# Second layer norm: statistics from ScalarE's accumulator, both normalisations on GpSimd, low weight parts one slot earlier

## The chip, the core and the metric

The kernel runs on one core of a Trainium2 chip. The core has five engines, each with an instruction queue of its own that runs in program order: TensorE (PE; its weight loads are shown apart as PEld), VectorE (DVE), ScalarE (ACT), GpSimd (POOL) and SyncE (SP), which issues most transfers here. Queues meet only at semaphores. The metric is the device time of one execution in microseconds; lower is better.

## What is computed

Input x is 4 batches of 1024 rows of 256 numbers. A gated cross attention over 77 context rows, with 16 heads of width 16 and only the 64 largest scores of each row kept, is followed by a gated feed-forward part that is a small recurrent network.

```
x = x + tanh(g_xattn) * xattn(layernorm(x), ctx, top 64 of 77 scores)     # wq, wk, wv, wo with biases
y = layernorm(x)                                                          # the second norm, over 256 columns
# over the batch as 4 steps, rows as independent lanes:
f = sigmoid(y_t wf + c uf + bf);  i = sigmoid(y_t wi + c ui + bi);  g = tanh(y_t wc + c uc + bc)
c = f*c + i*g
out = x + tanh(g_ffn) * tanh(y wo + c_final uo + bo)
```

A layer norm subtracts the row's mean and divides by the square root of its variance plus 1e-5.

## The kernel before

The 4096 rows are 32 tiles of 128 rows, one row per partition. A loop of 17 steps `i`, each with two slots u = 0 and u = 1, runs in every engine's queue (`pipeline`, and one function `slot(i, u)` per engine). Slot t = 2i + u works on tile t and its neighbours: VectorE searches tile t's scores, TensorE and ScalarE take tile t-1 through softmax and the value product, tile t-2 gets its residual and its second norm, tiles t+1 to t+8 are prepared. Each step i also passes one pair of tiles, k = i-2, through the recurrent gates. An even and the odd slot behind it are called a pair of slots below; they share the work on one pair of tiles.

The order within a slot is the order of the statements in the engine's `slot` function; there is no scheduler. What matters here:

- VectorE (line 630 on): `largest` (MAX8, line 621) and `take_out` (MATCH_REPLACE8 with its MATCH_VALUE_LOAD, line 627) drop the 13 least scores of 77 in two rounds. Between them stand the first norm's statistics of tile t+8 (bn_stats 545, bn_aggr 550; until tile 31 is reached in slot 23), the second norm's of tile t-2 (651, 656), which wait for the residual (`x2_in`), the row minimum `negmin` of tile t+1 (662), which waits for its raw scores, and `rden`, one over the softmax sum of tile t-1 (676), which waits for `ctxs`. The first MAX8 of a slot waits for `neg_in`.
- GpSimd (line 425 on), in an odd slot: residual of tile t-2 (416), two bias additions (410), the first norm's inverse deviation (398, 400, 403, 405), the second norm's (352, 355, 357), `from_least` of tile t+1 (421, it raises `neg_in` for VectorE), `divide` of tile t-1 (370, it makes `ctxn` for TensorE), one gate operation (466). In an even slot: residual, three operations on the recurrent state (473, 435, 481), the second norm's inverse deviation, `from_least`, `divide`, two operations on the forget gate (489, 492) and the state's low part (500).
- ScalarE (line 865 on): first `attn`, the scaled copy of the attention's result out of PSUM (872), then the absolute value of `kept` (877), for which TensorE's transposes wait (1078); later both normalisations as one activation with the row's scale and bias each: `xhat` of tile t+4 (762) and `yhat` of tile t-2 (929).
- TensorE (line 1170 on): transposes of `kept` (1078), gate products (1116), softmax times values (1220), the transpose of `ctxn` (1241), the output projection (1262), whose result is `attn`, scores (1165), transposes of `xhat` (1057) and `yhat` (1124).

The gate weights are split once into a high part (`weights_high`, ScalarE, all eight at the end of slot 1) and a low part (`weights_low`, GpSimd, line 363: four in slot 2 and four in slot 3, in both ahead of `from_least`).

Of the kernel before, what the change touches and what calls it, by code (L numbers as in the profile page):

```python
# [37 lines left out]
P = 128  # L38
# [93 lines left out]
def build(nc, x, ctxT, mask, w_attn, w_ffn, cols, brows, gates, out):  # L132
    x_rows = x.rearrange("b n d -> (b n) d")
    out_rows = out.rearrange("b n d -> (b n) d")
    with ExitStack() as stack:
# [35 lines left out]
        nm1, nm2 = sb("nm1", [P, T]), sb("nm2", [P, 1])  # L171
        warm = sb("warm", [P, 4 * P], BF16)
        st2, mv2, ve2, rs2 = sb("st2", [P, 6]), sb("mv2", [P, 2]), sb("ve2", [P, 1]), sb("rs2", [P, 1])
# [66 lines left out]
        xhat_in, xT_ps, xT_in = sem("xhat_in"), sem("xT_ps"), sem("xT_in")  # L240
# [70 lines left out]
        def _(pool):  # L311
# [37 lines left out]
            def inverse_deviation(t, mv, ve, rs, nm, var_in, eps_in, rs_in, rstd, applied):  # L349

                hold(pool, held, var_in, t + 1)
                nc.gpsimd.tensor_scalar(ve[:], mv[:, 1:2], EPS, None, ALU.add).then_inc(eps_in, 1)
                at_least(pool, eps_in, t + 1)
                at_least(pool, applied, t)
                nc.gpsimd.tensor_tensor(rs[:], ve[:], minus_half[:], ALU.pow).then_inc(rs_in, 1)
                hold(pool, held, rs_in, t + 1)
                nc.gpsimd.tensor_scalar(nm[:], mv[:, 0:1], rs[:], -1.0, ALU.mult, ALU.mult).then_inc(rstd, 1)
# [36 lines left out]
            def first_deviations(n):  # L394

                lo, hi = LN1_GROUPS[n]
                pool.wait_ge(ln1_var, hi)
                nc.gpsimd.tensor_scalar(ve1[:, lo:hi], mv1[:, lo:hi, 1], EPS, None, ALU.add).then_inc(ln1_eps, 1)
                pool.wait_ge(ln1_eps, n + 1)
                nc.gpsimd.tensor_tensor(rs1[:, lo:hi], ve1[:, lo:hi], minus_half[:].broadcast_to([P, hi - lo]),  # L400
                                        ALU.pow).then_inc(rs1_in, 1)
                pool.wait_ge(rs1_in, n + 1)
                nc.gpsimd.tensor_tensor(nm1[:, lo:hi], mv1[:, lo:hi, 0], rs1[:, lo:hi], ALU.mult).then_inc(ln1_nm, 1)
                pool.wait_ge(ln1_nm, n + 1)
                nc.gpsimd.tensor_scalar(nm1[:, lo:hi], nm1[:, lo:hi], -1.0, None, ALU.mult).then_inc(rstd1, 1)

            def add_bias(s):

                pool.wait_ge(xhat_in, s + 1)
# [15 lines left out]
            def slot(i, u):  # L425
                t = 2 * i + u
                if there(t - 2):
                    residual(t - 2)
                if u == 0:
# [9 lines left out]
                else:  # L439
                    for s in (t + 2, t + 3):  # L440
# [14 lines left out]
                if t == 0:  # L455
                    set_up_state()
# [82 lines left out]
        def _(dve):  # L539
# [90 lines left out]
            def slot(i, u):  # L630
# [16 lines left out]
                if there(t - 2):  # L647
                    s = t - 2
                    hold(dve, held, x2_in, s + 1)
                    hold(dve, held, rstd2, s)  # L650
                    nc.vector.bn_stats(st2[:], xres[:, bass.ds(s, 1), :]).then_inc(ln2_stat, 1)  # L651
                if there(t):
                    take_out(neg, top1, u, range(BEFORE_STATS, BEFORE_STATS + 3))
                if there(t - 2):
                    hold(dve, held, ln2_stat, t - 1)
                    nc.vector.bn_aggr(mv2[:], st2[:]).then_inc(ln2_var, 1)
# [87 lines left out]
        def _(act):  # L744
# [13 lines left out]
            def normalise(s):  # L758
# [4 lines left out]
                                     bias=nm1[:, s:s + 1], scale=rs1[:, s:s + 1]).then_inc(xhat_in, 1)  # L763
# [591 lines left out]
```

## Time and profile before

| | us |
|---|---|
| median of 3 runs | 510.05 (507.96 to 510.55) |
| profiled execution, its time | 507.35 |
| its span on the core | 505.6 |
| VectorE busy | 469.3 (93%) |
| TensorE busy | 454.3 (90%) |
| GpSimd busy | 344.5 (68%) |
| ScalarE busy | 314.3 (62%) |

The profiled execution is one of several, and its time is its span and 1.75 us around it. The page of the profile gives busy times, the span in 40 slices, the chain of work that ended last and the costliest groups; the timeline view gives single instructions with the idle time ahead of them and what ended it. Busy time alone says little here, since matmuls are pipelined and overlapping spans count once; where an instruction's real cost is wanted, the distance from its start to the next instruction's start is the better measure.

### The profile page before, as it was taken

Reading aid. Unit: us, or ns where it says so; the run is one execution under the profiler, and the core shown is the slowest. Engines: PE = TensorE matmul, PEld = TensorE weight load, DVE = VectorE, ACT = ScalarE, POOL = GpSimd, SP = SyncE. Lnnn points to the kernel's source line nnn. Section 1 sums busy time; section 2 is a strip of 40 time slices with the busy share of each in tenths; the row PEclk is TensorE's granted clock in tenths of the full one; section 3 lists DMA queues with packets and bytes.
Section 4 is the critical chain, followed back from the end, with each engine's and each line's share of the span. In section 5 each row is a group of like instructions: output and inputs, shape, how many; then the busy total and the mean of one; then the engine's idle time right before and its main releaser. Section 6 shows DMA issues by size and latency. Waiting matters only on the chain.

```text
span 505.6 us, 12120 instructions
## 1 busy us (share of the span) xinstructions
PE 454.3 (90%) x3269; PEld 391.1 (77%) x3269; DVE 469.3 (93%) x3387; ACT 314.3 (62%) x666; POOL 344.5 (68%) x449
## 2 busy tenths in 40 slices
PE   7887738999999999999999999999999999699960
PEld 4555537898988888889888888888888989698860
DVE  5799988999999999999999999999999999974766
ACT  3675545666767667575767676666676766546442
POOL 6942794767786868585867767676867666627654
PEclk9955878999999999999999999999999999889995
DMA  8920000000000000000000000000000000000224
GB/s 282 297 66 0 1 2 0 2 3 2 2 1 3 2 2 0 2 3 2 1 3 2 2 2 1 1 3 3 1 2 3 1 1 2 2 1 1 85 84 166
DMA packets 12883, 13.06 MB, mean 26 GB/s; under 512 B 1168, under 2 KB 12688, under 8 KB 12816
## 3 DMA queue, kind: packets, MB, share of 16 engines
q1 hardware_dynamic: 12384, 12.25, 7.6%
q8 instruction: 26, 0.43, 0.4%
q14 instruction: 41, 0.34, 0.2%
q10 hardware_dynamic: 432, 0.05, 0.1%
HBM read 8.10 MB, written 4.19 MB: 24 GB/s over the span
## 4 chain that ended last, share of the span: by engine, by line
DVE 76%; PE 11%; POOL 6%; issue 3%; ACT 2%; DMA 1%; SPq 0%; DVEq 0%; ACTq 0%; POOLq 0%
DVE top L621 24%; DVE neg L627 18%; DVE kept L627 18%; DVE negmin L662 7%; PE g_ps L1116 3%; POOL wfl L363 2%; DVE xres L713 2%; DVE st L651 2%; DVE st L545 1%; PE c_ps L1220 1%; PE o_ps L1262 1%; PE s_ps L1116 1%; POOL neg L421 1%; PE pt_ps L1078 1%; DVE rden L676 1%
## 5 line engine op out<-in xcount | busy, mean ns | idle before, releaser
L621 DVE MAX8 top<-neg 128x8 f32<-128x77 f32 x1024 | 149.8, 220 | 1.6 <-POOL neg L421 1.5
L627 DVE MATCH_REPLACE8 neg<-top,neg 128x77 f32<-128x77 f32 x512 | 107.5, 220 | 0.0
L627 DVE MATCH_REPLACE8 kept<-top,neg 128x77 f32<-128x77 f32 x512 | 106.9, 220 | 0.1
L421 POOL TENSOR_TENSOR neg<-neg,negmin 128x1232 f32<-128x1232 f32 x31 | 69.8, 2252 | 49.4 <-DVE negmin L662 49.4
L1220 PE MATMUL c_ps<-vbd,probT 128*128 128x51 f32 (+2 forms) x640 | 77.1, 278 | 0.0
L1220 PEld LDWEIGHTS c_ps<-vbd,probT 128*128 128x128 f32 (+1 forms) x640 | 76.0, 196 | 0.4
L815 ACT ACTIVATE probT<-pt_ps,escale 128x512 f32<-128x512 f32 x64 | 44.4, 698 | 34.6 <-PE pt_ps L1078 34.6
L1078 PE MATMUL pt_ps<-ident,kept 128*128 128x128 f32 x320 | 49.0, 285 | 10.8 <-ACT kept L877 7.9
L416 POOL TENSOR_TENSOR xres<-xres,attn 128x256 f32<-128x256 f32 x32 | 23.6, 736 | 48.7 <-ACT attn L872 48.5
L1165 PE MATMUL s_ps<-kbd,qT 64*128 64x154 f32 (+2 forms) x320 | 55.7, 402 | 0.0
L942 ACT ACTIVATE ctxnT<-o_ps 128x256 f32<-128x256 f32 x32 | 12.3, 384 | 67.9 <-PE o_ps L1241 67.9
L1078 PEld LDWEIGHTS pt_ps<-ident,kept 128*128 128x128 f32 x320 | 35.3, 142 | 18.6 <-ACT kept L877 12.1
L1165 PEld LDWEIGHTS s_ps<-kbd,qT 64*128 64x128 f32 (+1 forms) x320 | 33.9, 194 | 19.9 <-issue 14.9
L662 DVE TENSOR_REDUCE negmin<-neg 128x16 f32<-128x1232 f32 x31 | 44.1, 1422 | 0.0
L877 ACT ACTIVATE kept<-kept 128x1232 f32<-128x1232 f32 x32 | 39.1, 1222 | 2.8 <-DVE kept L627 2.8
L1116 PE MATMUL g_ps<-state_h,wfh 128*128 128x256 f32 x172 | 39.4, 311 | 0.0
L627 DVE MATCH_VALUE_LOAD neg<-top,neg 128x8 f32 x512 | 39.0, 76 | 0.3
L627 DVE MATCH_VALUE_LOAD kept<-top,neg 128x8 f32 x512 | 38.5, 75 | 0.0
L1262 PE MATMUL o_ps<-wa,ctxnT 128*128 128x256 f32 x128 | 36.5, 410 | 1.4 <-ACT ctxnT L942 1.3
L1116 PE MATMUL g_ps<-yTl,wfh 128*128 128x256 f32 x172 | 35.5, 289 | 0.0
L1116 PE MATMUL g_ps<-state_h,wfl 128*128 128x256 f32 x172 | 35.0, 285 | 0.0
L1116 PE MATMUL g_ps<-state_l,wfh 128*128 128x256 f32 x172 | 34.8, 284 | 0.0
(180 smaller groups left out, 1173.4 us busy)
## 6 DMA issues: line engine op xcount, KB each, us to landing
xres<-x_dram SPq DMA_DIRECT2D x16, 256.0 KB, 4.7
out_dram<-xres SPq DMA_DIRECT2D x16, 256.0 KB, 2.2
hpre<-w_ffn_dram SPq DMA_DIRECT2D x1, 2048.0 KB, 12.3
hpre<-w_attn_dram SPq DMA_DIRECT2D x2, 256.0 KB, 4.2
brow<-brows_dram SPq DMA_DIRECT2D x1, 384.0 KB, 6.0
hpre<-ctxT_dram SPq DMA_DIRECT2D x1, 308.0 KB, 3.6
wa<-w_attn_dram SPq DMA_DIRECT2D x1, 256.0 KB, 4.5
wa<-w_attn_dram SPq DMA_DIRECT2D x8, 32.0 KB, 5.2
```

Of the source, the lines that this page charges most:

```text
L416: nc.gpsimd.tensor_tensor(xres[:, s], xres[:, s], attn[:], ALU.add).then_inc(x2_in, 1)
L421: nc.gpsimd.tensor_tensor(neg[:, v], neg[:, v], negmin[:, v].rearrange("p (h o) -> p h o", o=1) .broadcast_to([P, H, NK]), ALU.add).then_i ...
L621: done = nc.vector.max(top[:, h], neg[:, u, h])
L627: done = nc.vector.match_replace(dst[:, u, h], top[:, h], neg[:, u, h], -BIG)
L662: nc.vector.tensor_reduce(negmin[:, v], neg[:, v], AX.X, ALU.min, negate=True).then_inc(min_in, 1)
L815: nc.scalar.activation(probT[:, v, 4 * g:4 * g + 4].rearrange("p c n -> p (c n)"), bank[:], ACT.Exp, scale=escale[:, bass.ds(b, 1)]).then_ ...
L877: nc.scalar.activation(kept[:, v], kept[:, v], ACT.Abs).then_inc(mag_in, 1)
L1078: last = nc.tensor.transpose(pt_ps[(u + g) % 2][0:rows(c), (c % 4) * P:(c % 4 + 1) * P], kept[:, 1 - u].rearrange("p h n -> p (h n)") [:, ...
L1116: last = mm(dst, a, b, start=start and n == 0, stop=stop and n == len(terms) - 1, **checks)
L1165: last = mm(s_ps[:, a, o * NK:(o + n) * NK], qT[r0:r1, m, v], kbd[r0:r1, (i + 1) // IB, c:c + n, :].rearrange("p h n -> p (h n)"), start=F ...
L1220: last = mm(c_ps[:, h0 * (DH + 1):(h0 + nh) * (DH + 1)], probT[0:rows(c), v, c], vbd[0:rows(c), bass.ds(b, 1), c, 0:nh * (DH + 1)] .rearra ...
L1262: last = mm(o_ps[:, D:2 * D], ctxnT[:, v, m], wa[:, 1, m, :], start=(m == 0), stop=(m == KD - 1))
```

## The change

The second norm's mean and variance no longer come from VectorE. ScalarE's `attn` copy also sums its output along the row (`attn_sum`); GpSimd turns that into the negative mean `nmean2`, with the mean of x known from the first norm and the mean of the added bias in `mean_b`. A second ScalarE activation squares x minus the mean and sums the squares (`sq2`; its elementwise output goes to `yhat` and is overwritten). GpSimd makes the inverse deviation of that and writes `yhat` itself with one tensor_scalar (add, multiply) with two [128,1] operands. `xhat` of tiles 4 and up is written by GpSimd in the same manner (subtract, multiply); ScalarE's activation for it stays for the first four tiles. The first norm's two operations for the scale-times-mean term go for all but the first tiles, and one for `mean_b` comes.

The order on GpSimd changes: in an even slot the second norm stands behind the forget gate, at the slot's end; the state's low part moves from the even slot's end into the odd slot, behind the residual. The low weight parts move to slot 1, four ahead of `from_least` and four behind `divide`; the high parts to the end of slot 0 and into slot 1.

```diff
+            def negative_mean(s):
+                at_least(pool, attn_in, s + 1)
+                at_least(pool, rstd2, s - 1)
+                pool.wait_ge(mean_b_in, ln1_group(s) + 1)
+                nc.gpsimd.tensor_scalar(nmean2[:, s % 2:s % 2 + 1], attn_sum[:, s % 2:s % 2 + 1], -1.0 / D,
+                                        mean_b[:, s:s + 1], ALU.mult, ALU.subtract).then_inc(nmean2_in, 1)
+            def second_norm(s):
+                pool.wait_ge(sq2_in, s + 1)
+                nc.gpsimd.tensor_scalar(ve2[:], sq2[:, s % 2:s % 2 + 1], 1.0 / D, EPS, ALU.mult, ALU.add
+                                        ).then_inc(ln2_eps, 1)
+                pool.wait_ge(ln2_eps, s + 1)
+                nc.gpsimd.tensor_tensor(rs2[:], ve2[:], minus_half[:], ALU.pow).then_inc(rs2_in, 1)
+                pool.wait_ge(rs2_in, s + 1)
+                at_least(pool, yT_ps, s // 2)
+                nc.gpsimd.tensor_scalar(yhat[:, s % 2], xres[:, s], nmean2[:, s % 2:s % 2 + 1], rs2[:],
+                                        ALU.add, ALU.mult).then_inc(rstd2, 1)
+            def first_norm(s):
+                at_least(pool, xT_ps, s - 1)
+                pool.wait_ge(rstd1, ln1_group(s) + 1)
+                nc.gpsimd.tensor_scalar(xhat[:, s % 2], xres[:, s], mv1[:, s, 0:1], rs1[:, s:s + 1],
+                                        ALU.subtract, ALU.mult).then_inc(xhat_in, 1)
...
                 if there(t - 2):
                     residual(t - 2)
+                    negative_mean(t - 2)
...
                 else:
+                    if there(i - 1, IT):
+                        state_low(i - 1)
                     for s in (t + 2, t + 3):
                         if there(s):
                             add_bias(s)
                     if t + 5 in range(AHEAD, T):
                         first_deviations(ln1_group(t + 5))
-                if there(t - 2):
-                    inverse_deviation(t - 2, mv2, ve2, rs2, nm2, ln2_var, ln2_eps, rs2_in, rstd2, yhat_in)
-                if t == 2:
+                        biased_means(ln1_group(t + 5))
+                    if there(t - 2):
+                        second_norm(t - 2)
+                if there(t + 4):
+                    first_norm(t + 4)
+                if t == 1:
                     weights_low(range(4))
-                if t == 3:
-                    weights_low(range(4, 8))
                 if there(t + 1):
                     from_least(t + 1, 1 - u)
                 if there(t - 1):
                     divide(t - 1, 1 - u)
+                if t == 1:
+                    weights_low(range(4, 8))
...
-                if u == 0 and there(i - 1, IT):
-                    state_low(i - 1)
+                if u == 0 and there(t - 2):
+                    second_norm(t - 2)
...
+            def squares(s):
+                act.wait_ge(x2_in, s + 1)
+                act.wait_ge(nmean2_in, s + 1)
+                at_least(act, ln2_eps, s - 1)
+                at_least(act, yT_ps, s // 2)
+                nc.scalar.activation(yhat[:, s % 2], xres[:, s], ACT.Square, bias=nmean2[:, s % 2:s % 2 + 1],
+                                     accum_out=sq2[:, s % 2:s % 2 + 1]).then_inc(sq2_in, 1)
...
-                    nc.scalar.activation(attn[:], o_ps[:, D:2 * D], ACT.Copy, scale=tg[:, 0:1]).then_inc(attn_in, 1)
+                    at_least(act, nmean2_in, s - 1)
+                    nc.scalar.activation(attn[:], o_ps[:, D:2 * D], ACT.Copy, scale=tg[:, 0:1],
+                                         accum_out=attn_sum[:, s % 2:s % 2 + 1]).then_inc(attn_in, 1)
...
-                if t == 1:
-                    weights_high(range(8))
+                    weights_high(range(4))
```

On VectorE the rows of one slot, from its first MAX8 to the second round, are before (`neg` and `kept` are the score buffers, `st` and `mv` the statistics):

```order
L621 MAX top1<-neg 128x8 x15
L545 BN_STATS st1<-xres 128x6 [waits ln1_var,x_in1]
L627 MATCH_REPLACE neg<-top1,neg 128x77 [waits top1_in]
L627 MATCH_REPLACE neg<-top1,neg 128x77 x3
L550 BN_AGGR mv1<-st1 128x2 [waits ln1_stat]
L651 BN_STATS st2<-xres 128x6 [waits rstd2,x2_in]
L627 MATCH_REPLACE neg<-top1,neg 128x77 x3
L656 BN_AGGR mv2<-st2 128x2 [waits ln2_stat]
L627 MATCH_REPLACE neg<-top1,neg 128x77 x9
L662 TENSOR_REDUCE negmin<-neg 128x16 [waits raw_in]
```

and after:

```order
L664 MAX top1<-neg 128x8 x15
L588 BN_STATS st1<-xres 128x6 [waits ln1_var,x_in2]
L670 MATCH_REPLACE neg<-top1,neg 128x77 [waits top1_in]
L670 MATCH_REPLACE neg<-top1,neg 128x77 x3
L593 BN_AGGR mv1<-st1 128x2 [waits ln1_stat]
L670 MATCH_REPLACE neg<-top1,neg 128x77 x12
L697 TENSOR_REDUCE negmin<-neg 128x16 [waits raw_in]
```

The second pair of statistics and the queue's waits for the residual are gone; nothing else moved.

On GpSimd the rows of an odd slot, from the end of the even slot ahead of it to its `divide`, are before:

```order
L492 TENSOR_TENSOR gate_in<-gate_in,state 128x512 [waits f_in]
L500 TENSOR_TENSOR state_l<-state,state_h 128x512 [waits state_h_in]
L416 TENSOR_TENSOR xres<-xres,attn 128x256 [waits attn_in,biased]
L410 TENSOR_TENSOR xres<-xres,tgbo 128x256 [waits xhat_in] x2
L398 TENSOR_SCALAR ve1<-mv1 128x2 [waits ln1_var]
L400 TENSOR_TENSOR rs1<-ve1,minus_half 128x2 [waits ln1_eps]
L403 TENSOR_TENSOR nm1<-mv1,rs1 128x2 [waits rs1_in]
L405 TENSOR_SCALAR nm1<-nm1 128x2 [waits ln1_nm]
L352 TENSOR_SCALAR ve2<-mv2 128x1 [waits ln2_var]
L355 TENSOR_TENSOR rs2<-ve2,minus_half 128x1 [waits yhat_in,ln2_eps]
L357 TENSOR_SCALAR nm2<-mv2,rs2 128x1 [waits rs2_in]
L421 TENSOR_TENSOR neg<-neg,negmin 128x1232 [waits min_in]
```

and after, from the same place (the even slot's second norm stands ahead of the residual, its three rows are like those of the odd slot):

```order
L451 TENSOR_TENSOR xres<-xres,attn 128x256 [waits attn_in,biased]
L356 TENSOR_SCALAR nmean2<-attn_sum,mean_b 128x1 [waits mean_b_in,rstd2,attn_in]
L543 TENSOR_TENSOR state_l<-state,state_h 128x512 [waits state_h_in]
L445 TENSOR_TENSOR xres<-xres,tgbo 128x256 [waits xhat_in] x2
L417 TENSOR_SCALAR ve1<-mv1 128x2 [waits ln1_var]
L428 TENSOR_TENSOR rs1<-ve1,minus_half 128x2 [waits ln1_eps]
L436 TENSOR_SCALAR mean_b<-mv1,tb 128x2 [waits tb_in,ln1_var]
L362 TENSOR_SCALAR ve2<-sq2 128x1 [waits sq2_in]
L365 TENSOR_TENSOR rs2<-ve2,minus_half 128x1 [waits ln2_eps]
L368 TENSOR_SCALAR yhat<-xres,nmean2,rs2 128x256 [waits yT_ps,rs2_in]
L375 TENSOR_SCALAR xhat<-xres,mv1,rs1 128x256 [waits rstd1,xT_ps]
L456 TENSOR_TENSOR neg<-neg,negmin 128x1232 [waits min_in]
```

Three 128x256 normalisations of a pair of slots now stand between the forget gate and the odd slot's `from_least`; the fourth, the even slot's `xhat`, stands ahead of that slot's own `from_least`.

## Rows read from the trace of the kernel before

**Rows 1.** The page: busy times by engine, and the chain that ended last.
```profile
PE 454.3 (90%) x3269; PEld 391.1 (77%) x3269; DVE 469.3 (93%) x3387; ACT 314.3 (62%) x666; POOL 344.5 (68%) x449
...
DVE 76%; PE 11%; POOL 6%; issue 3%; ACT 2%; DMA 1%; SPq 0%; DVEq 0%; ACTq 0%; POOLq 0%
```
**Rows 2.** Timeline of VectorE: start us, us, line, instruction, idle time ahead and its releaser.
```profile
50.29 0.43 DVE L651 BATCH_NORM_STATS2 st<-xres 128x6 f32<-128x256 f32 x1 [0.51 <-POOL xres L416]
64.11 0.43 DVE L651 BATCH_NORM_STATS2 st<-xres 128x6 f32<-128x256 f32 x1 [0.31 <-POOL xres L416]
75.67 2.34 DVE L621 MAX8 top<-neg 128x8 f32<-128x77 f32 x16 [1.54 <-POOL neg L421]
81.66 0.43 DVE L651 BATCH_NORM_STATS2 st<-xres 128x6 f32<-128x256 f32 x1 [2.41 <-POOL xres L416]
95.27 0.40 DVE L651 BATCH_NORM_STATS2 st<-xres 128x6 f32<-128x256 f32 x1
...
336.68 0.38 DVE L651 BATCH_NORM_STATS2 st<-xres 128x6 f32<-128x256 f32 x1
...
441.81 0.42 DVE L651 BATCH_NORM_STATS2 st<-xres 128x6 f32<-128x256 f32 x1
...
468.50 0.43 DVE L651 BATCH_NORM_STATS2 st<-xres 128x6 f32<-128x256 f32 x1 [6.61 <-POOL xres L416]
```
**Rows 3.** Timeline of VectorE within slot 16, around both second-norm instructions.
```profile
242.88 0.38 DVE L651 BATCH_NORM_STATS2 st<-xres 128x6 f32<-128x256 f32 x1
243.19 0.06 DVE L627 MATCH_VALUE_LOAD neg<-top,neg 128x8 f32 x1
...
243.80 0.16 DVE L656 BATCH_NORM_AGGREGATE mv<-st 128x2 f32<-128x6 f32 x1
243.89 0.05 DVE L627 MATCH_VALUE_LOAD neg<-top,neg 128x8 f32 x1
```
**Rows 4.** Timeline of TensorE: transposes of kept and of ctxn in odd slots.
```profile
120.78 0.66 PE L1078 MATMUL pt_ps<-ident,kept 128*128 128x128 f32 x4 [0.24 <-ACT kept L877]
146.94 0.66 PE L1078 MATMUL pt_ps<-ident,kept 128*128 128x128 f32 x4 [0.24 <-ACT kept L877]
...
263.89 0.41 PE L1241 MATMUL o_ps<-ident,ctxn 128*128 128x128 f32 x2 [0.36 <-POOL ctxn L370]
```
**Rows 5.** Timeline of GpSimd from the forget gate of slot 16 to the divide of slot 17.
```profile
250.32 0.62 POOL L489 TENSOR_SCALAR gate_in<-gate_in 128x512 f32<-128x512 f32 x1
...
256.81 0.20 POOL L403 TENSOR_TENSOR nm<-mv,rs 128x2 f32<-128x2 f32 x1
...
257.45 0.22 POOL L352 TENSOR_SCALAR ve<-mv 128x1 f32<-128x1 f32 x1
...
258.44 0.27 POOL L357 TENSOR_SCALAR nm<-mv,rs 128x1 f32<-128x1 f32 x1
260.64 2.25 POOL L421 TENSOR_TENSOR neg<-neg,negmin 128x1232 f32<-128x1232 f32 x1 [1.93 <-DVE negmin L662]
263.12 0.62 POOL L370 TENSOR_TENSOR ctxn<-ctxs,rden 128x256 f32<-128x256 f32 x1 [0.23 <-DVE rden L676]
```
**Rows 6.** Groups by line and shape, GpSimd: busy us, mean ns of one, idle before.
```profile
L489 POOL TENSOR_SCALAR gate_in<-gate_in 128x512 f32<-128x512 f32 x16 | 10.2, 639 | 7.1 <-ACT gate_in L834 7.1
L357 POOL TENSOR_SCALAR nm<-mv,rs 128x1 f32<-128x1 f32 x32 | 9.1, 285 | 3.3
```
**Rows 7.** Timeline of VectorE and GpSimd at 19 us, ahead of slot 0.
```profile
19.09 1.18 DVE L585 TENSOR_TENSOR neg<-neg,negmin 128x462 f32<-128x462 f32 x2
19.26 1.74 POOL L523 TENSOR_SCALAR tgbo<-brow,tg 128x256 f32<-128x256 f32 x1
```
**Rows 8.** Groups by line and shape, ScalarE.
```profile
L872 ACT ACTIVATE attn<-o_ps,tg 128x256 f32<-128x256 f32 x32 | 15.2, 474 | 20.5 <-PE o_ps L1262 20.4
L988 ACT ACTIVATE tg<-gcol 128x2 f32<-128x2 f32 x1 | 0.2, 205 | 0.0
```
**Rows 9.** Timeline of GpSimd in slot 3.
```profile
68.49 4.94 POOL L363 TENSOR_TENSOR wfl<-hpre,wfh 128x512 fp32r<-128x512 f32 x4
```

More of the change, by code:

```diff
@@ L399, in first_deviations, with biased_means @@
                 pool.wait_ge(ln1_eps, n + 1)
[L400 to L405, printed above, removed]
+                if n < 2:
+                    nc.gpsimd.tensor_tensor(rs1[:, lo:hi], ve1[:, lo:hi], minus_half[:].broadcast_to([P, hi - lo]),
+                                            ALU.pow).then_inc(rs1_in, 1)
+                    pool.wait_ge(rs1_in, n + 1)
+                    nc.gpsimd.tensor_tensor(nm1[:, lo:hi], mv1[:, lo:hi, 0], rs1[:, lo:hi], ALU.mult
+                                            ).then_inc(ln1_nm, 1)
+                    pool.wait_ge(ln1_nm, n + 1)
+                    nc.gpsimd.tensor_scalar(nm1[:, lo:hi], nm1[:, lo:hi], -1.0, None, ALU.mult).then_inc(rstd1, 1)
+                else:
+                    nc.gpsimd.tensor_tensor(rs1[:, lo:hi], ve1[:, lo:hi], minus_half[:].broadcast_to([P, hi - lo]),
+                                            ALU.pow).then_inc(rstd1, 1)
+            def biased_means(n):
+                lo, hi = LN1_GROUPS[n]
+                pool.wait_ge(ln1_var, hi)
+                pool.wait_ge(tb_in, 1)
+                nc.gpsimd.tensor_scalar(mean_b[:, lo:hi], mv1[:, lo:hi, 0], tb[:], None, ALU.add
+                                        ).then_inc(mean_b_in, 1)
             def add_bias(s):
-                pool.wait_ge(xhat_in, s + 1)
+                if s < 4:
+                    pool.wait_ge(xhat0_in, s + 1)
+                else:
+                    pool.wait_ge(xhat_in, s - 3)
                 nc.gpsimd.tensor_tensor(xres[:, s], xres[:, s], tgbo[:], ALU.add).then_inc(biased, 1)
@@ L454, in slot @@
                     divide(t - 1, 1 - u)
+                if t == 1:
+                    weights_low(range(4, 8))
                 if t == 0:
+                    for n in range(3):
+                        biased_means(n)
                     set_up_state()
@@ L914, in slot @@
                     exps(i, u, (0,))
+                if u == 1 and there(t - 2):
+                    squares(t - 2)
                 if u == 0 and there(k - 1, IT):
@@ L921, in slot @@
                     gate(k, 1)
-                if there(t + 4):
-                    normalise(t + 4)
+                if u == 0 and there(t - 2):
+                    squares(t - 2)
+                if t == 1:
+                    weights_high(range(4, 8))
                 context(t - 1)
-                if there(t - 2):
-                    s = t - 2
-                    at_least(act, yT_ps, i - 1)
-                    hold(act, held, rstd2, s + 1)
-                    nc.scalar.activation(yhat[:, u:u + 1], xres[:, bass.ds(s, 1), :], ACT.Identity,
-                                         bias=nm2[:], scale=rs2[:]).then_inc(yhat_in, 1)
                 if u == 0 and there(i - 1, IT):
@@ L960, in slot @@
                     values(range(KC))
-                if t == 1:
-                    weights_high(range(8))
+                    weights_high(range(4))
+                    act.wait_ge(pool_set, 14)
+                    nc.scalar.activation(yhat[:, 0], tgbo[:], ACT.Copy, scale=1.0 / D, accum_out=tb[:]).then_inc(tb_in, 1)
                 if u == 1 and slot_is(i, IT - 1):
```

35 lines of the change are left out of this document (12 added, 23 removed).

## The prediction

> **What bounds the kernel now.** I read the busy times and the chain that ended last [rows 1], then VectorE's timeline slot by slot, then the other three engines at the places where they meet it. VectorE carries 76% of the chain; TensorE, second in the chain, is busy almost as long. VectorE's second-norm statistics are a good clock, since they run once per slot: from 95.27 to 336.68 (18 slots) a slot takes 13.41 us, from 336.68 to 441.81 (8 slots, in which the first norm's statistics have ended) 13.14 us [rows 2]. In neither stretch does the timeline show a wait of VectorE, while ahead of 95.27 four rows do: 0.51, 0.31, 1.54 and 2.41 us. So the loop has a start that stalls, a steady part at VectorE's pace, and a tail.
>
> TensorE is close behind in the steady part. It waits in an odd slot for the absolute value of `kept` (0.24) and for `ctxn` (0.36) [rows 4]. Between 120.78 and 146.94 it took a whole pair of slots in 26.16 us [rows 4], while VectorE's pair took 26.82. I take 26.1 to 26.2 as the pair that TensorE, with its in-order waits, can do now.
>
> **The change, part by part.**
>
> VectorE's saving. From the start of the second-norm bn_stats to the next instruction is 0.31 us, from bn_aggr 0.09 [rows 3]: 0.40 per slot. With VectorE alone a pair becomes 26.82 - 0.80 = 26.02, and a late one 26.28 - 0.80 = 25.48.
>
> What TensorE gives back. A pair at 26.02 is below TensorE's 26.16. The new accumulator output lengthens `attn`, which stands ahead of the absolute value in ScalarE's queue, and TensorE already waits for that. No row shows an accumulator; the bounds are 0 and the smallest activation, 205 ns against 474 of `attn` now [rows 8]. I take 0.1 us, in the middle since neither row is nearer, and only in the odd slot where the wait is. So TensorE's pair is 26.2, and that sets the pace: 9 early pairs (18 slots) gain 0.6 each, 5.4 us, and 4 late pairs gain 0.1 each, 0.4 us. At 0 the pair is 26.1 (1.3 us more over 13 pairs), at 0.2 it is 26.3 (1.3 us less, late pairs then 0).
>
> ScalarE itself. It loses two normalisations per slot and gains one square with a bias, priced like `attn` at about 0.5; it was 62% busy [rows 1], and the square stands where it waits for TensorE. Cost nothing; if the cover were gone, at most that 0.5 in a slot.
>
> GpSimd, the open price. Call X the time of one 128x256 tensor_scalar with [128,1] operands. Low end: 285 ns for one column with such an operand, plus 0.69 ns per column, from 639 ns at 512 columns with immediates [rows 6], is 0.46. High end: 1.74 us, the only row of this form and size [rows 7]. But that one lay beside two VectorE additions from 19.09 to 20.27 [rows 7], and ended 0.73 after them; if it stood still beside them, X is about 0.73. I take 0.47: the immediate form streams the same data at a known rate, was timed 16 times, and the other row is a single one in a disturbed place.
>
> The Trainium skill speaks to both readings. GPSIMD Engine Reference, 4.1 Engine selection, calls elementwise work with two inputs on GpSimd about twice as slow as on VectorE and that with one input roughly line rate; by it X is near the low end. SBUF — State Buffer, Who interferes with whom, says that a VectorE instruction with two SBUF inputs contends with a GpSimd instruction that reads SBUF; by it the 1.74 in [rows 7] is mostly a wait. Against the pages stands the 0.73 left over; with it for X the sum comes out as the first rival's.
>
> What X does. In the stretch from the forget gate to the odd slot's divide GpSimd now runs from 250.32 to 258.71 and then waits 1.93 for `negmin` [rows 5]. After: 8.39 us, less 0.64 (two operations of the first norm, 256.81 to 257.45), less 0.27 for `nm`, plus 0.28 for `nmean2` (as `nm`) and 0.30 for `mean_b` (an estimate: two such small operations took 0.64 above), plus 0.99 for the even slot's deviation (257.45 to 258.44) and three X: 9.05 + 3X. `from_least` can start at 259.37 + 3X: with 0.47 at 260.78, against 260.64 now. To fit a pair that is 0.6 shorter the stretch must start about 0.5 earlier; it can, because the divide ahead of it waits for VectorE's `rden` (0.23) [rows 5], and VectorE is then ahead. So up to about X = 0.53 GpSimd hides behind TensorE, and each 0.1 beyond costs 0.3 per pair: the pair is 26.2 + 3(X - 0.53). Behind a late divide stand `ctxn`, TensorE's transposes of it, `attn` and all of the next slot. `second_norm` also waits for the squares; these come after the residual and have the state's low part and the bias additions (over 2.5 us) as cover.
>
> The start. The weights' low parts (4.94 us for four [rows 9]) stood ahead of `from_least` in slots 2 and 3 and held up VectorE there. In slot 1 GpSimd has time for them, since VectorE needs that slot's `from_least` only at its end; the four behind divide end before the next `negmin`. So slots 2 to 5, which took 95.27 - 50.29 = 44.98 plus the 0.51 ahead of it, go at VectorE's own pace, three slots of 13.0: 39.0. That is 6.5 less; 0.3 I give back, since the divide of slot 1 comes later and delays TensorE. Gain 6.2, bounds 4 and 7. The high weight parts fit ScalarE's idle time at the end of slot 0.
>
> The tail. VectorE's 6.61 at 468.50 [rows 2] is no prize: the chain goes on through the residual, and where bn_stats, bn_aggr and ScalarE's `yhat` stood there are now `nmean2`, a square and GpSimd's `yhat`. Taken as 0, bounds -1 and +1.
>
> Sum: 5.4 + 0.4 + 6.2 + 0 = 12.0. The profiled execution had 507.35 with 1.75 around its span; it would have 495.35. Its time lies 2.7 below the median of the runs shown, 510.05, so the median I predict is **498.0**.
>
> **The rivals.**
>
> GpSimd at X = 0.73 (the remainder in [rows 7]): the pair is 26.8, the early pairs gain nothing, and slots 2 to 5 lose 2 x 0.6. Gain 5.0 + 0.4 = 5.4, time 504.6. For it: the remainder. Against it: the immediate form's rate.
>
> GpSimd becomes the bound, X of 0.9 and more (slower than before): at 0.9 the pair is 27.3, 9 pairs lose 4.5, the start gains 4.0 and the late pairs 0.4, so the sum is about 0; from there on it is slower. At 1.0 the pair is 27.6 and the time about 513.5; at 1.74 the pair is 29.8, the 9 early pairs lose 27 and the time is near 538. For it: the only row of that form, and a busy odd slot. Against it: the neighbour that row had. The Trainium skill's GPSIMD page, 8. Key points, calls VectorE structurally about twice as fast for elementwise work; that would be this rival, and no row before shows it for a one-input form undisturbed.
>
> TensorE's pair does not shrink: `kept` waits longer for `attn`, or `ctxn` comes no earlier, and the steady part gains 0. Gain 6.2, time 503.8. For it: the two waits in [rows 4] are tied to ScalarE and GpSimd, not to the removed statistics. Against it: the pair of 26.16.
>
> VectorE stays the pace at 26.02 and 25.48, with a better tail: gain 7.2 + 3.2 + 6.2 + 1, time 492.5. Against it: TensorE's own pair.
>
> **How the numbers follow.** Forecast 0.40 (its own range, from the bounds on the start, tail and accumulator, 494 to 503), X near 0.73 0.20 (500 to 509), GpSimd bound 0.30 (510 to 538), TensorE unmoved 0.07, VectorE's pace 0.03. The range from 492.5 to 517 leaves out only the upper half of the GpSimd case and a little below, some 0.18. A measurement of this kernel can tell about 0.5% from no change, so faster is below 507.5 and slower above 512.6. Faster: 0.39 + 0.12 + 0.04 + 0.03 = 0.58. Same: 0.01 + 0.07 + 0.03 + 0.04 = 0.15, from the edges of the forecast, the second case, the fourth and the third. Slower: 0.27, nearly all of the GpSimd case and mishaps of others.
>
> **What would show it.** In the profile after: the means of GpSimd's two 128x256 tensor_scalar groups (0.47 or not) decide most. If right, VectorE's slot is about 13.1 by the first norm's bn_stats, TensorE's waits for `ctxn` in odd slots stay below 0.4 each, VectorE has no wait for `neg` in slots 2 to 5, and `rden` or `negmin` show small waits, TensorE's share. Wrong if `ctxn` has a wait of 1 us or more in odd slots (GpSimd), if the wait for `kept` grows past 0.4 (accumulator), or if slots 1 and 2 show new stalls (weights).

## The result and the profile after

The changed kernel takes 514.55 us (median of 4 runs, 513.81 to 516.38), the kernel before 509.0 beside it (4 runs, 507.90 to 510.55): a ratio of 1.0112, 95% interval 1.0067 to 1.0157. It is 1.1% slower. The forecast was 498.0, so the direction was wrong; of the rivals it is the second, GpSimd as the bound ("At 1.0 the pair is 27.6 and the time about 513.5"), and the time lies inside the range. That it lies so near to this rival's time is luck: the pair came out at 27.16, and the start, where that rival has a gain of 4.0, lost 3.3.

The profiled execution had 513.81 with a span of 512.1. Where its 6.5 us over the span of before (505.6) lie is read from VectorE's first-norm statistics, which run once per slot until slot 23. The timeline of VectorE, kernel before (start us, us, engine, line, instruction), at slots 0, 5 and 23:

```profile
22.57 0.40 DVE L545 BATCH_NORM_STATS2 st<-xres 128x6 f32<-128x256 f32 x1
...
94.03 0.42 DVE L545 BATCH_NORM_STATS2 st<-xres 128x6 f32<-128x256 f32 x1
...
335.45 0.40 DVE L545 BATCH_NORM_STATS2 st<-xres 128x6 f32<-128x256 f32 x1
```

and of the changed kernel, at slots 0 to 5 and 23:

```profile
23.25 0.41 DVE L588 BATCH_NORM_STATS2 st<-xres 128x6 f32<-128x256 f32 x1
36.15 0.41 DVE L588 BATCH_NORM_STATS2 st<-xres 128x6 f32<-128x256 f32 x1
54.02 0.41 DVE L588 BATCH_NORM_STATS2 st<-xres 128x6 f32<-128x256 f32 x1
68.68 0.41 DVE L588 BATCH_NORM_STATS2 st<-xres 128x6 f32<-128x256 f32 x1
81.68 0.41 DVE L588 BATCH_NORM_STATS2 st<-xres 128x6 f32<-128x256 f32 x1
97.96 0.41 DVE L588 BATCH_NORM_STATS2 st<-xres 128x6 f32<-128x256 f32 x1
...
342.43 0.41 DVE L588 BATCH_NORM_STATS2 st<-xres 128x6 f32<-128x256 f32 x1
```

| us of the profiled executions | before | forecast | after |
|---|---|---|---|
| up to slot 0 | 22.57 | 22.57 | 23.25 |
| slots 0 to 4 | 71.46 | 65.3 | 74.71 |
| slots 5 to 22 (9 pairs) | 241.42 (26.82 a pair) | 236.0 (26.2) | 244.47 (27.16) |
| slot 23 to the end | 170.15 | 169.7 | 169.67 |

So two terms failed clearly: the steady pair, 0.34 longer in place of 0.6 shorter, and the start, 3.3 longer in place of 6.2 shorter. The last row fits the forecast only as a sum. VectorE's `negmin` of slots 24 and 30 divides it; kernel before, then the changed kernel:

```profile
352.68 1.42 DVE L662 TENSOR_REDUCE negmin<-neg 128x16 f32<-128x1232 f32 x1
431.55 1.42 DVE L662 TENSOR_REDUCE negmin<-neg 128x16 f32<-128x1232 f32 x1
```

```profile
359.84 1.44 DVE L697 TENSOR_REDUCE negmin<-neg 128x16 f32<-128x1232 f32 x1 [0.61 <-ACT neg L951]
439.72 1.43 DVE L697 TENSOR_REDUCE negmin<-neg 128x16 f32<-128x1232 f32 x1
```

These three late pairs took 78.87 before and take 79.88 now, 1.0 longer; what is left to the end of the span took 74.05 and takes 72.38, 1.7 shorter. (Slot 0 begins between 22.5 and 27.2 in the profiles of this study; stretches are therefore counted from slot 0.)

The groups by line and shape of the changed kernel (busy us, mean ns of one, idle before) show the price X that the forecast left open. There are two of them:

```profile
L375 POOL TENSOR_SCALAR xhat<-xres,mv,rs 128x256 f32<-128x256 f32 x28 | 34.7, 1241 | 0.0
L368 POOL TENSOR_SCALAR yhat<-xres,nmean,rs 128x256 f32<-128x256 f32 x32 | 18.0, 562 | 3.4
```

`yhat` (add, multiply) takes 562 ns, 0.09 us above the 0.47 that was taken; `xhat` (subtract, multiply), the same tile and the same kinds of operands, 1241 ns. The same view shows ScalarE's accumulator as an instruction of its own behind the copy:

```profile
L917 ACT ACTIVATE attn<-o_ps,tg 128x256 f32<-128x256 f32 x32 | 15.2, 474 | 22.2 <-issue 16.6 <-PE o_ps L1310 5.6
L917 ACT ACTIVATION_READ_ACCUMULATOR attn<-o_ps,tg 128x1 f32 x32 | 6.2, 193 | 0.0
```

The timeline of GpSimd from the forget gate to the odd slot's divide, the stretch of [rows 5]:

```profile
229.96 0.62 POOL L532 TENSOR_SCALAR gate_in<-gate_in 128x512 f32<-128x512 f32 x1 [0.99 <-ACT gate_in L878]
...
237.26 0.24 POOL L417 TENSOR_SCALAR ve<-mv 128x2 f32<-128x2 f32 x1
...
238.69 0.19 POOL L362 TENSOR_SCALAR ve<-sq 128x1 f32<-128x1 f32 x1
...
240.16 1.24 POOL L375 TENSOR_SCALAR xhat<-xres,mv,rs 128x256 f32<-128x256 f32 x1
241.37 2.25 POOL L456 TENSOR_TENSOR neg<-neg,negmin 128x1232 f32<-128x1232 f32 x1
243.58 0.62 POOL L389 TENSOR_TENSOR ctxn<-ctxs,rden 128x256 f32<-128x256 f32 x1
```

Before, `from_least` (L421) stood 1.93 us idle for `negmin` in this stretch [rows 5]; now it starts without a wait, 11.41 us behind the forget gate. The forecast's sum was 9.05 + 3X; with two X of 0.56 and one of 1.24 that is 11.41. That GpSimd's stretch sets the pace now is the reading that experiments 2 and 10 test; TensorE's waits fit it. Its timeline in the same pair, the two rows with a wait (of before: [rows 4]):

```profile
234.37 0.66 PE L1126 MATMUL pt_ps<-ident,kept 128*128 128x128 f32 x4 [0.32 <-ACT kept L923]
...
244.34 0.41 PE L1289 MATMUL o_ps<-ident,ctxn 128*128 128x128 f32 x2 [0.71 <-POOL ctxn L389]
```

The wait for `ctxn` rose from 0.36 to 0.71, that for `kept` from 0.24 to 0.32. VectorE, 93% busy before [rows 1] and 90% now, waits for the others: the waits of the changed kernel on VectorE (us in total, times, longest) begin with

```profile
DVE negmin L697 <- ACT neg L951: 9.8, 14, 2.7
DVE rden L711 <- ACT ctxs L890: 9.4, 24, 2.2
```

In the start, GpSimd's and TensorE's waits name what is late. GpSimd, then TensorE, changed kernel:

```profile
POOL mean_b L436 <- ACT yhat L1007: 8.1, 1, 8.1
```

```profile
PE pt_ps L1105 <- POOL xhat L375: 3.5, 1, 3.5
```

Both occur in slot 0. TensorE's transposes of `xhat` of tile 4 stand ahead of the value rows in its queue, and that `xhat` now comes from GpSimd, behind three bias additions and the ones of the value matrix. ScalarE's bias sum `tb` (L1007) follows the value rows and, since the weights were moved, four high parts (2.18 us), GpSimd's first biased means wait for it, and behind those stand the state, two bias additions, another `xhat`, the low weight parts, and only then `from_least` and the divide of slot 1:

```profile
39.75 2.28 POOL L409 COPY state<-col 128x512 f32<-128x512 f32 x4
41.99 1.41 POOL L445 TENSOR_TENSOR xres<-xres,tgbo 128x256 f32<-128x256 f32 x2
43.39 1.23 POOL L375 TENSOR_SCALAR xhat<-xres,mv,rs 128x256 f32<-128x256 f32 x1
44.59 4.94 POOL L382 TENSOR_TENSOR wfl<-hpre,wfh 128x512 fp32r<-128x512 f32 x4
49.48 2.24 POOL L456 TENSOR_TENSOR neg<-neg,negmin 128x1232 f32<-128x1232 f32 x1
51.69 0.62 POOL L389 TENSOR_TENSOR ctxn<-ctxs,rden 128x256 f32<-128x256 f32 x1
```

Slot 1 took 17.87 us (36.15 to 54.02) instead of the 13.0 that the forecast put there.

### The profile page after: what moved, and what is told of

Same layout as the page of the kernel before. It is cut to its first block and busy times, and to the rows that moved or that the text cites. A ratio compares the mean times of both kernels' runs of the same rounds, so it can differ in the third digit from the quotient of the medians.

```text
span 512.1 us, 12190 instructions
## 1 busy us (share of the span) xinstructions
PE 453.7 (89%) x3269; PEld 392.0 (77%) x3269; DVE 461.5 (90%) x3323; ACT 304.0 (59%) x704; POOL 393.1 (77%) x498
## 5 line engine op out<-in xcount | busy, mean ns | idle before, releaser
L670 DVE MATCH_VALUE_LOAD neg<-top,neg 128x8 f32 x512 | 41.5, 81 | 0.3
L670 DVE MATCH_VALUE_LOAD kept<-top,neg 128x8 f32 x512 | 39.8, 78 | 0.0
L375 POOL TENSOR_SCALAR xhat<-xres,mv,rs 128x256 f32<-128x256 f32 x28 | 34.7, 1241 | 0.0
L1164 PE MATMUL g_ps<-yTh,wfl 128*128 128x256 f32 x172 | 34.5, 281 | 0.0
```

The costliest lines, as they stand in the source:

```text
L375: nc.gpsimd.tensor_scalar(xhat[:, s % 2], xres[:, s], mv1[:, s, 0:1], rs1[:, s:s + 1], ALU.subtract, ALU.mult).then_inc(xhat_in, 1)
L670: done = nc.vector.match_replace(dst[:, u, h], top[:, h], neg[:, u, h], -BIG)
L1164: last = mm(dst, a, b, start=start and n == 0, stop=stop and n == len(terms) - 1, **checks)
```

## The experiments

Theories: **A**, the first norm's form on GpSimd, 1.24 us, lengthens the stretch and so the pair. **B**, the start is lost through the work put on GpSimd in slots 0 and 1; in one version of it through the low weight parts, in another through `xhat` of the first tiles. **D**, rival to A: TensorE, or the accumulator's read ahead of `kept`, sets the pair. In what follows "0 to 5" is the time from slot 0 to slot 5, "pair" the ninth part of slots 5 to 22, both read as above. Ratios are to the kernel before, run beside each group of experiments, with 95% intervals. The code shown leaves out waits and semaphore counts in places, and its comments are put in here.

**1. The forms by themselves** (forms), behind the changed kernel's last work on GpSimd:

```diff
+            for rep in range(3):
+                nc.gpsimd.tensor_scalar(o, x, m, r, ALU.add, ALU.mult)        # L588
+                nc.gpsimd.tensor_scalar(o, x, m, r, ALU.subtract, ALU.mult)   # L590
+                nc.gpsimd.tensor_scalar(o, x, mv, rv, ALU.add, ALU.mult)      # L592
+                nc.gpsimd.tensor_scalar(o, x, mv, rv, ALU.subtract, ALU.mult) # L594
+                nc.gpsimd.tensor_scalar(o, x, rv, m, ALU.mult, ALU.add)       # L596
+                nc.gpsimd.tensor_scalar(o, x, r, None, ALU.mult)              # L598
+                nc.gpsimd.tensor_scalar(o, x, m, None, ALU.subtract)          # L600
+                nc.gpsimd.tensor_scalar(o, x, 0.3, 0.7, ALU.subtract, ALU.mult) # L602
+                nc.gpsimd.tensor_scalar(o, x, r, m, ALU.mult, ALU.subtract)   # L604
```

> The changed kernel, with 27 further GpSimd instructions of 128x256 behind its last work, nine forms three times each, that write a buffer which nobody reads any more; VectorE has then nothing beside them. It prices the forms by themselves. If the slow instruction is slow for its first operation, every form that begins with subtract takes about 1.24 us, with either pair of row operands, and add then multiply 0.56 with either. If it is slow for the operand mean (a column of a buffer with two values per tile), the two forms with that operand take 1.24 and the others 0.56. If it was contention with VectorE, all take about 0.56. Multiply alone by a row operand should come out near 1.8 if the profile's one row of that form (1.85) was undisturbed, and near 0.5 if it was.

Timeline of GpSimd in that kernel, the two first rows of the first round and the whole second round:

```profile
503.86 1.49 POOL L588 TENSOR_SCALAR xhat<-xhat,nmean,rs 128x256 f32<-128x256 f32 x1
505.45 2.06 POOL L590 TENSOR_SCALAR xhat<-xhat,nmean,rs 128x256 f32<-128x256 f32 x1
...
514.79 0.55 POOL L588 TENSOR_SCALAR xhat<-xhat,nmean,rs 128x256 f32<-128x256 f32 x1
515.44 1.23 POOL L590 TENSOR_SCALAR xhat<-xhat,nmean,rs 128x256 f32<-128x256 f32 x1
516.77 0.56 POOL L592 TENSOR_SCALAR xhat<-xhat,mv,rs 128x256 f32<-128x256 f32 x1
517.42 1.22 POOL L594 TENSOR_SCALAR xhat<-xhat,mv,rs 128x256 f32<-128x256 f32 x1
518.74 0.55 POOL L596 TENSOR_SCALAR xhat<-xhat,rs,nmean 128x256 f32<-128x256 f32 x1
519.39 0.93 POOL L598 TENSOR_SCALAR xhat<-xhat,rs 128x256 f32<-128x256 f32 x1
520.42 0.92 POOL L600 TENSOR_SCALAR xhat<-xhat,nmean 128x256 f32<-128x256 f32 x1
521.43 1.07 POOL L602 TENSOR_SCALAR xhat<-xhat 128x256 f32<-128x256 f32 x1
522.60 1.22 POOL L604 TENSOR_SCALAR xhat<-xhat,rs,nmean 128x256 f32<-128x256 f32 x1
```

Here `m` and `r` are the row operands of `yhat`, `mv` and `rv` those of `xhat`. It is the operations. Add with multiply, in either order and with either pair of operands, takes 0.55 to 0.56; a subtraction in either place 1.22 to 1.23 with row operands and 1.07 with immediates; a multiply or a subtract alone 0.92 to 0.93, more than add and multiply fused. The operand `mv` makes no difference. And the first two rows, which lay beside VectorE's last work, cost 0.94 and 0.83 more than the same rows later; VectorE's timeline there (start us, us) is

```profile
499.33 8.03 DVE L774 SCALAR_TENSOR_TENSOR xres<-hpre,tg,xres 128x512 f32<-128x512 f32 x7
```

**2. The quick operation in its place** (x_add):

```diff
-                                        ALU.subtract, ALU.mult).then_inc(xhat_in, 1)
+                                        ALU.add, ALU.mult).then_inc(xhat_in, 1)
```

> The changed kernel with add in place of subtract as the first operation of the first norm's normalisation on GpSimd, so the mean is added where it should be taken away; all work and all waits stay. Theory A (the normalisation's 1.24 us on GpSimd sets the odd slot and with it the pair): if add takes 0.56, the stretch in GpSimd from the forget gate to the divide is 0.68 shorter, 9 pairs gain 0.6 to 0.7 each, and the time is 508 to 509. If add takes 1.24 as well, the time stays at 514. Theory D (TensorE or ScalarE's accumulator sets the pair): no change, 513 to 515, even if add is quick.

502.52 us, ratio 0.9862 (0.9783 to 0.9940); `xhat` took 555 ns, the pair 26.48, 0 to 5 took 70.68. One operation, the same work, and the kernel is faster than before instead of slower: theory A. The stretch is 0.68 shorter by the two prices, and the pair became 0.68 shorter. The gain was larger than the expected 508 to 509, because 4.0 of the 10.1 us of span came in slots 0 to 4, where the expectation counted nothing; the pairs gave 6.2, as expected.

**3. The first norm's normalisation back on ScalarE** (xhat_scalar):

```diff
-                if there(t + 4):
-                    first_norm(t + 4)          # GpSimd
...
+                if there(t + 4):
+                    normalise(t + 4)           # ScalarE, ahead of context
```

> The changed kernel with the first norm's normalisation of all tiles on ScalarE, as in the kernel before; the second norm's stays on GpSimd. GpSimd loses 1.24 per slot and gets back two small operations per pair (0.44). Theory A: the odd stretch is 0.8 shorter, 9 early pairs gain 0.7 to 0.8, about 7 us, and the start gains 2 to 3 since tile 4 no longer waits behind GpSimd's bias additions: 503 to 507. Theory D (ScalarE's longer queue or TensorE): the normalisation adds about 0.5 to ScalarE in each slot, so 514 or slower.

501.75 us, ratio 0.9828 (0.9763 to 0.9894), a little better than theory A's 503 to 507; pair 26.43, 0 to 5 took 67.34, with slots 1 to 3 at 13.01, 12.99 and 13.01. ScalarE's longer queue cost nothing that shows.

**4. and 5. The weights' place**, once undone in the changed kernel (weights_back) and once done alone in the kernel before (before_weights). The edit of before_weights on GpSimd; the high parts on ScalarE move with it, and weights_back is the reverse:

```diff
-                if t == 2:
+                if t == 1:
                     weights_low(range(4))
-                if t == 3:
-                    weights_low(range(4, 8))
...
+                if t == 1:                     # behind divide
+                    weights_low(range(4, 8))
```

> The changed kernel with the gate weights' high and low parts where they were before: high parts at the end of slot 1, low parts four in slot 2 and four in slot 3, all ahead of the search's subtraction. Theory B (the start lost time because the low parts in slot 1 hold up the divide and the next subtraction): slot 5 begins up to 4 us earlier, 510 to 512. Rival (the start's loss is the first norm of tile 4 and the biased means on GpSimd, and the weights' move did bring the gain that was forecast): 516 to 520, since slots 2 and 3 get their stalls back.

> The kernel before with only the weights moved as the change moves them: high parts at the end of slot 0 and in slot 1, low parts four ahead of the search's subtraction in slot 1 and four behind its divide. Nothing else is changed. The forecast's term for the start: slots 2 to 5 without the stalls of 1.54 and 2.41 us, a gain of 4 to 6 and the steady part at 26.8 per pair as before: 503 to 505. Rival (the move costs in slot 1 what it saves in slots 2 and 3, because the divide and the subtraction there stand behind the low parts): 508 to 512.

Undone, 516.68 us, ratio 1.0115 (1.0075 to 1.0154): no gain, 0 to 5 took 74.50, the stall only moved, to slot 3 (18.94 us). Done alone, 505.17, a little over the expected range, ratio 0.9859 (0.9798 to 0.9921): 0 to 5 took 66.09, 5.4 less than before, the pair stayed at 26.81. So in the kernel before the weights' move is worth 5.4, inside the forecast's bounds of 4 and 7; in the changed kernel it is worth nothing that shows: 0 to 5 takes 74.71 with it and 74.50 without. The version of theory B that blamed it falls.

**6. Only the start mended** (start8):

```diff
-                if there(t + 4):
+                if t + 4 in range(8, T):
                     first_norm(t + 4)          # GpSimd
...
+                if t + 4 < 8:
+                    normalise(t + 4)           # ScalarE
```

> The changed kernel with tiles 4 to 7 of the first norm normalised by ScalarE, so that GpSimd has none of that in slots 0 to 3; the slow subtracting form stays for the other tiles, and the weights stay where the change puts them. Theory B (the start's loss comes from the first norm on GpSimd in slots 0 and 1, the steady part's from the form's 1.24 us): from slot 0 to slot 5 it takes 66 to 67.5 us, 7 to 9 less than the 74.7 of the changed kernel, the pair stays at 27.1 to 27.2, time 506 to 508. Rival (the biased means and the low parts in slot 1 hold the start up as well): 71 and more, time 510 to 513.

508.22 us, a little over the expected range, ratio 0.9964 (0.9933 to 0.9996); 0 to 5 took 66.71, the pair stayed at 27.10. The biased means and the low parts are where they were, slots 1 to 3 go at 13.01, 13.00 and 13.00, and GpSimd's wait for `tb` is 2.5 instead of 8.1. The start was lost through `xhat` of the first tiles on GpSimd. The split between start and pairs is clean.

**7. and 8. Theory D**, both on the version with the first norm on ScalarE: without the copy's accumulator (no_sum), and with `kept` ahead of the copy in odd slots (abs_first):

```diff
-                    nc.scalar.activation(attn[:], o_ps[:, D:2 * D], ACT.Copy, scale=tg[:, 0:1],
-                                         accum_out=attn_sum[:, s % 2:s % 2 + 1]).then_inc(attn_in, 1)
+                    nc.scalar.activation(attn[:], o_ps[:, D:2 * D], ACT.Copy, scale=tg[:, 0:1]).then_inc(attn_in, 1)
```

```diff
+                if u == 1 and there(t - 1):    # moved ahead of attn
+                    at_least(act, kept_in, s + 1)
+                    nc.scalar.activation(kept[:, v], kept[:, v], ACT.Abs).then_inc(mag_in, 1)
```

> The version with the first norm's normalisation on ScalarE, without the accumulator on the copy of the attention's result: the row sum stays zero, so the second norm uses a wrong mean; everything else is as it was. It prices the accumulator of that copy. The forecast took 0.1 us in odd slots, with 0 and 0.2 as bounds. If the accumulator's read (0.19) delays the absolute value behind it by 0.1, TensorE's wait for kept falls from 0.33 to about 0.23 and the pair from 26.43 to 26.3; if the read costs its full 0.19, to 26.2; if it costs nothing, 26.43 stays.

> The version with the first norm's normalisation on ScalarE, in which a pair took 26.43 us, with one more edit: in odd slots ScalarE takes the absolute value of kept ahead of the copy of the attention's result, so the copy and its accumulator no longer stand before it. Theory D (TensorE's pair, with its wait of 0.33 for kept in odd slots, sets the pace, and VectorE waits for it at rden): the wait goes and the pair falls to about 26.1, VectorE's own, 13 pairs gain up to 0.3 each, time 498 to 500. Rival (the copy, now 0.6 later, holds up the residual, the squares and TensorE's next output in the same banks): the pair stays or grows, 502 to 506.

Without the accumulator (one run, 499.35 us) the pair stayed at 26.45, against 26.43 with it, where 26.3 was expected. TensorE's two waits in its timeline say why:

```profile
250.10 0.66 PE L1120 MATMUL pt_ps<-ident,kept 128*128 128x128 f32 x4 [0.23 <-ACT kept L918]
...
259.51 0.41 PE L1283 MATMUL o_ps<-ident,ctxn 128*128 128x128 f32 x2 [0.24 <-POOL ctxn L390]
```

The wait for `kept` fell by the expected 0.1 (from 0.33), and the gap ahead of the transposes of `ctxn` rose by as much (from 0.13): GpSimd's stretch, still there, took it. With `kept` first the kernel took 504.12, ratio 0.9856 (0.9798 to 0.9915); the wait for `kept` was gone, but the pair grew to 26.83, the rival's outcome: the later copy made GpSimd's residual wait 0.28 inside the stretch, and TensorE's wait for `ctxn` became 0.90. Theory D falls for these versions; what lies inside GpSimd's stretch decides even without `xhat` there.

**9. The quick form with the right sign, and the start mended** as in 6 (fast_form), with the negative mean from one small operation per pair:

```diff
+                    nc.gpsimd.tensor_scalar(nm1[:, lo:hi], mv1[:, lo:hi, 0], -1.0, None, ALU.mult)
...
-                nc.gpsimd.tensor_scalar(xhat[:, s % 2], xres[:, s], mv1[:, s, 0:1], rs1[:, s:s + 1],
-                                        ALU.subtract, ALU.mult)
+                nc.gpsimd.tensor_scalar(xhat[:, s % 2], xres[:, s], nm1[:, s:s + 1], rs1[:, s:s + 1],
+                                        ALU.add, ALU.mult)
```

> The changed kernel with two edits: the first norm's normalisation on GpSimd adds the negative mean and multiplies (the form that took 0.56 us) in place of subtracting and multiplying (1.22 to 1.24), with one small operation per pair for the negative mean; and tiles 4 to 7 are normalised by ScalarE, so that GpSimd is free of it in slots 0 to 3. Theory A and B together: GpSimd's odd stretch is 0.68 - 0.25 = 0.4 shorter than in the changed kernel and hidden, the pair is 26.4 to 26.5, the start goes at 13.0 per slot in slots 1 to 3 as it did with ScalarE's normalisation: 501 to 503. If the start's loss is elsewhere (the biased means or the low parts in slot 1), 506 to 509.

500.77 us, ratio 0.9775 (0.9720 to 0.9831); 0 to 5 took 65.73, the pair 26.59, a little over the expected 26.4 to 26.5.

**10. The same work at another place** (after_dev), the changed kernel with one move:

```diff
-                    if t + 5 in range(AHEAD, T):          # odd slot, ahead of second_norm
-                        first_deviations(ln1_group(t + 5))
-                        biased_means(ln1_group(t + 5))
...
                     input_gate(i - 2)
+                if u == 1 and t + 5 in range(AHEAD, T):   # odd slot's end
+                    first_deviations(ln1_group(t + 5))
+                    biased_means(ln1_group(t + 5))
```

> The changed kernel with one move: the first norm's deviations and biased means, 1.43 us per pair on GpSimd, go from the middle of the odd slot to its end, behind the input gate, where GpSimd waits 2.5 us for the attention's result. GpSimd does as much work as before, at another place. Theory A (the stretch from the forget gate to the odd slot's divide sets the pair, not GpSimd's sum): the stretch falls from 11.41 to about 10.0, the pair from 27.16 to 26.3 to 26.5, 9 pairs gain 6 to 7, time 507 to 508.5. Rival (GpSimd's whole work, 77% of the span, or TensorE sets the pair): no change, 513 to 515.

501.56 us, ratio 0.9827 (0.9771 to 0.9882), 5.4 below the expected range; the pair is 26.29, 0.01 below what was expected of A. GpSimd's timeline in one stretch:

```profile
222.75 0.62 POOL L532 TENSOR_SCALAR gate_in<-gate_in 128x512 f32<-128x512 f32 x1 [0.89 <-ACT gate_in L878]
...
232.74 2.25 POOL L456 TENSOR_TENSOR neg<-neg,negmin 128x1232 f32<-128x1232 f32 x1
```

9.99 us instead of 11.41, with the slow `xhat` still in it and the same work on GpSimd in a pair. For the steady pair, where the work stands decides, not how much there is. The 9 pairs gave 7.9 and the time behind slot 23 1.8. The rest lies in the start, which took 69.24 here against 74.71, although the code of slots 0 to 2 is unchanged. There slot 0 began 2.65 later, at 25.90, and slot 2 earlier, at 52.78. So a later slot 0 does not move the whole start back, and part of the loss is then not seen when counted from slot 0; why slot 2 even came earlier is not shown. The loss of the start is therefore not one number.

**11. and 12. All of it together**: the move of 10 on the version of 9 (best_pool) and on that of 3 (best_scalar).

> The version with the adding form and tiles 4 to 7 on ScalarE, plus the move of the deviations and biased means to the odd slot's end. The three findings together. If GpSimd's stretch still sets its pair of 26.59 (the wait of 0.29 for ctxn), the pair goes to 26.1 to 26.3, TensorE's own work and its wait of 0.33 for kept; 9 pairs gain 2.5 to 4: 496.5 to 498.5. If TensorE's order sets it already, 500 to 501.

> The version with the whole first norm's normalisation on ScalarE, plus the same move of the deviations and biased means. Its pair was 26.43 with waits of 0.33 for kept and 0.13 for ctxn. With GpSimd's stretch 1.9 us shorter the wait for ctxn goes: pair 26.2 to 26.3, 9 pairs gain 1 to 2, time 499.5 to 501. If ScalarE's longer queue sets it, no change, 501 to 502.

495.49 us, ratio 0.9705 (0.9659 to 0.9751), and 496.10, ratio 0.9711 (0.9655 to 0.9767): both better than expected and some 3% faster than the kernel before, and their intervals do not tell them apart. The pair is 26.15 in both; `xhat` on GpSimd is quick here:

```profile
L376 POOL TENSOR_SCALAR xhat<-xres,nm,rs 128x256 f32<-128x256 f32 x24 | 13.4, 557 | 0.0
```

TensorE's wait for `ctxn` is gone from its waits between 150 and 330 us; what is left there, in best_pool, is one line:

```profile
PE pt_ps L1130 <- ACT kept L925: 2.3, 7, 0.3
```

The two slots of a pair now take 13.01 and 13.14 on VectorE; in the longer one `rden`, which waits for the softmax sums from TensorE and ScalarE, starts 7.43 behind the slot's start (220.17 to 227.60) instead of 7.32 (207.16 to 214.48).

## Why the prediction was wrong, step by step

**VectorE's saving of 0.40 per slot: right.** A slot of VectorE without waits is 13.01 in the versions whose start is mended, so a pair is 26.02, the forecast's number.

**X, one price for both normalisations: the step that failed.** The prediction took "X the time of one 128x256 tensor_scalar with [128,1] operands" as 0.47 from a row with immediates, as if the operations did not matter. For add with multiply it is 0.56, for subtract with multiply 1.24. The nearest rows could not have shown that: the immediate row of [rows 6] is itself multiply with add, the quick pair. The other end, 1.74 in [rows 7], is a form with one operation, 0.94 where no VectorE addition lay beside it (after_dev) and 0.93 alone. So the reading of that row as disturbed was right: about 0.8 of it came with the neighbour, and the 0.73 "left over" was near the 0.93 of another form. The Trainium skill's SBUF — State Buffer (Who interferes with whom) says that a VectorE instruction with two SBUF inputs contends with a GpSimd instruction that reads SBUF. The trace agrees by 0.8 to 0.9 us where VectorE's began first (19.79 against 19.84 in the changed kernel, where that row took 1.85), but not where GpSimd's did: in x_add it began at 19.39, VectorE's addition at 19.81, and it took 0.94. The Trainium skill's GPSIMD Engine Reference (4.1 Engine selection) calls work with one input roughly line rate. The measurement shows no one rate, and decides: beside the 0.56 of add with multiply the other forms take 1.7 to 2.2 times as long.

**The stretch 9.05 + 3X, and the pair 26.2 + 3(X - 0.53): right in form.** With 2 x 0.56 + 1.24 the stretch comes out at the measured 11.41 and the pair at 26.97, against 27.16 measured. That it is the stretch that sets the pair is shown by experiment 10, which shortened it without taking work away. The sign set for it, a wait of 1 us or more for `ctxn`, was too high: 0.71 came with GpSimd as the bound.

**TensorE's pair of 26.2, and the accumulator at 0.1: right in size.** The read takes 0.19, and the wait for `kept` fell by 0.1 without it. A pair of 26.2 was reached only once the stretch was short enough (26.15); at 26.43 to 26.48 GpSimd was still part of it. In x_add, with X at 0.56 throughout, the forecast's formula gives 26.29 and the pair was 26.48, so the point at which X begins to matter lay lower than 0.53.

**The start's gain of 6.2: failed in the changed kernel, though its mechanism was right.** The weights' move alone gave 5.4. What was missed is that `xhat` of tiles 4 and 5 moves to GpSimd in slots 0 and 1: the part on X counted it only in the steady stretch. "In slot 1 GpSimd has time for them" held only without it, and so did the high parts' place at the end of slot 0, where they now delay `tb`. New stalls in slots 1 and 2 were set as a sign against the weights; they came (17.87 and 14.66), but through `xhat`. A moved step was counted in one place where it runs, and not in the others.

**The tail at 0, with 0.4 for the late pairs: right in their sum only, by luck.** The sum is 0.5 in the profile, but the three late pairs between slots 24 and 30 became 1.0 longer instead of 0.3 shorter, and what lies behind them became 1.7 shorter, more than the tail's bound of 1. Where the end gained that, no experiment tested.

## What to carry to other kernels

A price read from a row holds for that row's operations too: where a step moves to another engine, look for a row with the same pair of operations, or give the step a range that spans them; here the operation alone (add for subtract, experiment 2) made 1.0112 into 0.9862 of the time before. In a loop through several engines, the stretch of an in-order queue between its input and the one output that others wait for can set the pace, as it did here, though the engine was busy for only 77% of the span. Work that nobody awaits then belongs behind that output, at a place where the engine is idle anyway. And a step moved to another engine is to be followed through the first slots as well, where that engine has its set-up work.

## What was not expected of the hardware

On GpSimd a 128x256 tensor_scalar of float32 with two fused operations, add and multiply, takes 0.55 to 0.56 us, less than a multiply alone (0.93) or a subtract alone (0.92), while a subtraction in the pair makes it 1.22 with row operands and 1.07 with immediates. An add alone was not run. A GpSimd instruction that began behind a VectorE instruction with two inputs took 0.8 to 0.9 us longer (0.55 became 1.49, 0.94 became 1.85); one that began 0.42 us ahead of it took its 0.94. ScalarE's accumulator output costs an instruction of its own of 0.19 to 0.21 us. Why the forms differ no run shows. What would take the last 0.13 per pair between 26.15 and VectorE's own 26.02 was not tried.
